# The layer norm's inverse square root: by ScalarE's Sqrt and VectorE's reciprocal, or by VectorE alone

## The chip, the cores and the metric

The kernel runs on 8 cores of one Trainium2 chip. Each core has five engines that work on their own instruction streams and meet through semaphores: TensorE (PE, with its weight loads PEld), VectorE (DVE), ScalarE (ACT), GpSimd (POOL) and SyncE (SP). Every core works on its own, without exchange: two cores share one sequence of the batch, both compute the first block for all of its 512 tokens, and each does the second block for two of the four tiles of 128 queries. The metric is the time on the device of the slowest core, in microseconds, as a median over runs.

## What is computed

Two transformer blocks, each with attention and a feed-forward part side by side, behind a layer norm. Of the reference, cut to what matters here:

```python
def _layernorm(x, axis=-1, eps=1e-05):
    m = jnp.mean(x, axis=axis, keepdims=True)
    v = jnp.var(x, axis=axis, keepdims=True)
    return (x - m) / jnp.sqrt(v + eps)

x = L0_attn_hidden_states                     # (4, 512, 128)
xn = _layernorm(x, axis=-1)
x = x + _L0_attn_ref(xn, ...) + _L0_ffn_ref(xn, ...)   # windowed and class attention; 16 experts, top 4
xn = _layernorm(x, axis=-1)
x = x + _L1_attn_ref(xn, ...) + _L1_ffn_ref(xn, ...)   # causal attention; ternary weights
```

## The kernel before

The 512 tokens of a core lie as `TT` = 4 tiles of 128 partitions by 128 channels. Nothing is scheduled by a program: each engine's stream is written out by hand in its own block, in the order in which it runs, and an instruction that waits holds up all that stands behind it on its engine.

The first block begins when `x_in` has arrived. VectorE takes the statistics of four tiles (L607, L596) into `mv` (mean and variance), adds EPS to the variance (`ve`, L598), makes `rstd` = 1/sqrt(`ve`) with `inv_sqrt`, and writes the four tiles of `xn` (L602). TensorE transposes them (L977) into PSUM, ScalarE copies them to `xn_t`. `xn_t` feeds the class attention (L990, L992), the router's logits (L984 to L995) and the expert loop. ScalarE's stream at this place is: three DMA issues, the copy `w_h` of the first expert's weights (it waits for `w_f` to arrive), the copy `xn_t`, the class keys (L438), the Exp of the gates (L440), the Exp of the class scores (L443). Then 16 steps over the experts run, with the windowed attention woven in.

The second block begins with TensorE adding the expert sum and the attention into four PSUM tiles (L1218) and VectorE taking their statistics as they come (L850), `ve`, `inv_sqrt` and `xn` as above. While VectorE is at it, TensorE does `KEEP_UP` = 16 matmuls on constants (L1221, two passes each), written to hold its clock up, and then waits for each tile of `xn` to transpose it (L1224) and to pick the core's own query tiles (L1230). ScalarE copies the transposed tiles out of PSUM to `x2_t` (which lies in `att_t`), and TensorE projects keys, values and queries from it (L1241, L1244).

`inv_sqrt` works by VectorE alone: from the bits of `ve` a shift and a subtraction from the constant 0x5F3759DF give a first estimate, and three rounds of Newton's iteration, three instructions each, refine it. All are on 128x4 elements, one column for each tile, and `link` makes each wait for the one before. Before a change of function ScalarE needs another table; `bring_table` has it loaded early, by a 1x1 ACTIVATE on `table`, so that the load doesn't stand between a wait and its work. `copy` is an ACTIVATE with Copy, which works with any table. The names of the two functions that use `rstd` are `statistics` and `norm`.

Of the kernel before, what the change touches and what calls it, by code (L numbers as in the profile page):

```python
# [7 lines left out]
F32 = mybir.dt.float32  # L8
F32R = mybir.dt.float32r
BF16 = mybir.dt.bfloat16  # L10
U16 = mybir.dt.uint16
I32 = mybir.dt.int32
U32 = mybir.dt.uint32
ACT = mybir.ActivationFunctionType
AX = mybir.AxisListType
# [5 lines left out]
P = 128  # L21
B, S, D = 4, 512, 128
TT = S // P
# [19 lines left out]
VW = HD + 1  # L43
EPS = 1e-5
SCALE = 1.0 / math.sqrt(HD)
MAGIC = 0x5F3759DF

# [51 lines left out]
def build(nc, t):  # L101

    with ExitStack() as ctx:
        def sb(name, shape, dt=F32):
            return ctx.enter_context(nc.sbuf_tensor(name, shape, dt))
# [4 lines left out]
        def sems(names):  # L110
            return [sem(n) for n in names.split()]
# [20 lines left out]
        table = sb("table", [1, 2])  # L132
# [20 lines left out]
        st = sb("st", [P, TT, 6])  # L153
        mv = sb("mv", [P, TT, 2])
        ve, rstd, nt_a, xsq = (sb(n, [P, TT]) for n in ("ve", "rstd", "nt_a", "xsq"))
        bits = sb("bits", [P, TT], I32)


        rout_g = sb("rout_g", [P, 2, E])
# [79 lines left out]
        w1_arrived = [sem(f"w1_arrived{n}") for n in range(WBUF)]  # L239
        w2_arrived = [sem(f"w2_arrived{n}") for n in range(WBUF)]  # L240

        (zeroed, nat_zeroed, dv, xn_ready, xnT_full, xnT_done, split_done, routg_ready, logits_full, gsub_ready, gexp_done,
         dense_ready, gT_full, gT_done, qc_full, qblk_ready, kc_full, kc_done, sc_full, cmax_ready,
         cexp_done, pcls_ready, pT_full, pT_done, cpre_full, cpre_done, cv_full, cctx_ready, co_full, co_done, abs_ready,
         gam_full, tern_ready, q1_ready) = sems(
            "zeroed nat_zeroed dv xn_ready xnT_full xnT_done split_done routg_ready logits_full gsub_ready gexp_done "
            "dense_ready gT_full gT_done qc_full qblk_ready kc_full kc_done sc_full cmax_ready "
            "cexp_done pcls_ready pT_full pT_done cpre_full cpre_done cv_full cctx_ready co_full co_done abs_ready "
            "gam_full tern_ready q1_ready")
# [45 lines left out]
        def queries(tile):  # L295
            return QT if tile < NQ - 1 else LAST
# [4 lines left out]
        def nat_view(u):  # L301
            n, _, _, m = NATS[u]
            return bank(NAT_BANK + u % 2).rearrange("p (m w) -> p m w", m=m)
# [112 lines left out]
        def _(act):  # L416
            def copy(out, in_):
                return nc.scalar.activation(out, in_, ACT.Copy)  # L418
# [4 lines left out]
                          ).then_inc(wloc_arrived, 16)  # L423


            def high_w1(e):
                act.wait_ge(w1_arrived[e % WBUF], 16 * (e // WBUF + 1))
                if e >= 2:

                    act.wait_ge(h_full, (e - 1) * FC)  # L430
                copy(w1_h[:, e % 2, :], w1_f[:, e % WBUF, :]).then_inc(w1_high, 1)

            high_w1(0)
            act.wait_ge(xnT_full, 1)
            copy(xn_t[:, WIN:WIN + S], bank(MISC)).then_inc(xnT_done, 1)
# [7 lines left out]
            nc.scalar.activation(p_cls, ps[0:32, S_BANK + 1, :], ACT.Exp, bias=cstat[:, 0:1],  # L443
                                 accum_out=cstat[:, 1:2]).then_inc(cexp_done, 1)

            def bring_table(func):

                n = bring_table.count = bring_table.count + 1
                act.wait_ge(zeroed, 1)
                if n >= 2:  # L450
                    act.wait_ge(table_in, n - 1)
                nc.scalar.activation(table[:, 1:2], table[:, 0:1], func).then_inc(table_in, 1)  # L452

            bring_table.count = 0
            bring_table(ACT.Gelu)

            def gelu(s, f):
# [29 lines left out]
            for s in range(E):  # L487
                u = s - FIRST_SLOT
                if 0 <= u < UNITS0:
                    bring_table(ACT.Exp)  # L490
                    act.wait_ge(t_full, u + 1)
                    if u >= 2:
                        act.wait_ge(pv_full, u - 1)
                    n = queries(u // 2)
                    nc.scalar.activation(prob[:, u % 2, 0:2 * GH * n].rearrange("p (i c) -> p i c", i=GH),  # L495
                                         quad()[:, :, 0:2 * n], ACT.Exp, scale=SCALE).then_inc(exp_done, 1)
                    bring_table(ACT.Gelu)
                gelu(s, 0)
                gelu(s, 1)
                if s + 1 < E:  # L500
                    high_w1(s + 1)
                chore(CHORES.get((s, 0)))
                if s in (1, 2):
                    half = s - 1
                    for n in range(2):
                        act.wait_ge(stackT_full, half * 4 + n + 1)
                        copy(q_st[:, 2 * half + n, :], ps[:, S_BANK + n, :]).then_inc(stack_act, 1)
                gelu(s, 2)
                if 2 <= u < UNITS0 and u % 2 == 0:
                    context(u // 2 - 1)  # L510
                chore(CHORES.get((s, 1)))
                gelu(s, 3)
                if u == UNITS0 - 1:
                    context(NQ - 1)
                chore(CHORES.get((s, 2)))
# [3 lines left out]
            act.wait_ge(att_written, 1)  # L519
            act.wait_ge(co_done, 1)  # L520
            copy(att_t[:, 0:1], out_cls[:, :]).then_inc(att_done, 1)
            bring_table(ACT.Exp)
            act.wait_ge(tern_ready, 2)
            copy(q1_r[:, :], q1[:, 0, :]).then_inc(q1_ready, 1)


            act.wait_ge(x2T_full, 1)
# [45 lines left out]
        def _(dve):  # L573
            v = nc.vector
            done = [0]

            def link(ins):

                done[0] += 1
                ins.then_inc(dv, 1)  # L580
                dve.wait_ge(dv, done[0])

            def inv_sqrt(y, var, tmp, seed):
                link(v.tensor_scalar(seed, var.bitcast(I32), 1, None, ALU.logical_shift_right))
                link(v.tensor_scalar(seed, seed, -1.0, float(MAGIC), ALU.mult, ALU.add))
                for n in range(3):
                    y0 = seed.bitcast(F32) if n == 0 else y
                    link(v.tensor_tensor(tmp, y0, y0, ALU.mult))
                    link(v.scalar_tensor_tensor(out=tmp, in0=tmp, scalar=-0.5, in1=var, op0=ALU.mult, op1=ALU.mult))
                    link(v.scalar_tensor_tensor(out=y, in0=tmp, scalar=1.5, in1=y0, op0=ALU.add, op1=ALU.mult))  # L590

            def statistics():

                mean, var, tmp, total = mv[:, :, 0], mv[:, :, 1], nt_a[:, :], ve[:, :]
                for i in range(TT):
                    ins = v.bn_aggr(mv[:, i, :], st[:, i, :])  # L596
                link(ins)
                link(v.tensor_scalar(total, var, EPS, None, ALU.add))  # L598
                inv_sqrt(rstd[:, :], ve[:, :], nt_a[:, :], bits[:, :])

            def norm(src, i):
                return v.tensor_scalar(xn[:, i, :], src[:, i, :], mv[:, i, 0:1], rstd[:, i:i + 1], ALU.subtract, ALU.mult)  # L602
# [3 lines left out]
            for i in range(TT):  # L606
                ins = v.bn_stats(st[:, i, :], x_in[:, i, :])  # L607
            link(ins)
            statistics()
            for i in range(TT):  # L610
                norm(x_in, i).then_inc(xn_ready, 1)

# [6 lines left out]
                                        op0=ALU.mult, op1=ALU.mult))  # L619
# [220 lines left out]
            for i in range(TT):  # L840
                part = slice(i * P, (i + 1) * P)
                v.scalar_tensor_tensor(out=prod[:, (E - 1) % 2, part], in0=bank(Y_BANK)[:, part], scalar=b2[:, E - 1:E],
                                       in1=gate_b[:, (E - 1) % (2 * GATE_GROUP), part], op0=ALU.add, op1=ALU.mult
# [3 lines left out]
            y = ps[:, S_BANK:S_BANK + TT, 0:D]  # L847
            for i in range(TT):
                dve.wait_ge(yT_full, i + 1)
                ins = v.bn_stats(st[:, i, :], y[:, i, :])  # L850
            link(ins)
            statistics()
            for i in range(TT):
                norm(y, i).then_inc(xn2_ready, 1)

# [626 lines left out]
```

## Time and profile before

| | us |
|---|---|
| median of 3 runs | 222.8 (222.51 to 223.09) |
| the profiled execution | 221.93 |
| its span on the slowest core (core 3) | 220.1 |
| TensorE busy in the span | 207.2 (94%) |
| VectorE busy | 141.0 (64%) |
| ScalarE busy | 124.5 (57%), of it 33.4 in 26 table loads |
| share of the chain that ended last | TensorE 87%, VectorE 7%, issue 3%, DMA 2% |

The span runs from the first to the last instruction of a core; the profiled execution's time has 1.83 us around it. The shares of busy time say how much an engine does, not which of its work the end waits for: for that the chain of waits is read, which goes back from the last instruction to what released it. The granted clock is the one that the chip let TensorE have, as a share of 2.4 GHz; its lower level is 1.2 GHz.

### The profile page before, as it was taken

Reading aid. Unit: us, or ns where it says so; the run is one execution under the profiler, and the core shown is the slowest. Engines: PE = TensorE matmul, PEld = TensorE weight load, DVE = VectorE, ACT = ScalarE, POOL = GpSimd, SP = SyncE. Lnnn points to the kernel's source line nnn. Section 1 sums busy time; section 2 is a strip of 40 time slices with the busy share of each in tenths; the row PEclk is TensorE's granted clock in tenths of the full one; section 3 lists DMA queues with packets and bytes.
Section 4 is the critical chain, followed back from the end, with each engine's and each line's share of the span. In section 5 each row is a group of like instructions: output and inputs, shape, how many; then the busy total and the mean of one; then the engine's idle time right before and its main releaser. Section 6 shows DMA issues by size and latency. Waiting matters only on the chain.

```text
span 220.1 us, 3664 instructions; the slowest of 8 cores (213.8 to 220.1 us)
## 1 busy us (share of the span) xinstructions
PE 207.2 (94%) x1356; PEld 133.9 (61%) x1356; DVE 141.0 (64%) x359; ACT 124.5 (57%) x192; POOL 42.6 (19%) x52
## 2 busy tenths in 40 slices
PE   8569999899999999999999999999999899899993
PEld 8446876575566666666666755665658876543332
DVE  0836786467677867866876776566546978686012
ACT  2013755458878878779679688683701250073750
POOL 7020201213224223322422332242200000000000
PEclk9955999999999999999999999999999999999999
DMA  4798074212207303307212023010000000000000
GB/s 114 125 334 325 7 279 165 82 19 81 95 8 271 105 3 95 96 4 262 87 36 95 15 83 97 0 51 1 0 0 3 0 0 0 3 0 0 0 4 24
DMA packets 7206, 16.35 MB, mean 74 GB/s; under 512 B 899, under 2 KB 1924, under 8 KB 6676
## 3 DMA queue, kind: packets, MB, share of 16 engines
q1 hardware_dynamic: 6724, 15.50, 21.0%
q10 hardware_dynamic: 464, 0.61, 1.7%
q8 instruction: 11, 0.18, 0.3%
q14 instruction: 7, 0.06, 0.1%
HBM read 15.94 MB, written 0.16 MB: 73 GB/s over the span
## 4 chain that ended last, share of the span: by engine, by line
PE 87%; DVE 7%; issue 3%; DMA 2%; DVEq 0%
PE ps L1051 21%; PE ps L1027 7%; PE ps L1029 7%; PE ps L1028 7%; PE ps L1279 3%; PE ps L1118 3%; PE ps L1315 3%; PE ps L1327 3%; DMA x_in<-in_x 2%; PE ps L1156 2%; PE ps L1046 2%; PE ps L1142 2%; PE ps L1281 2%; PE ps L1115 2%; PE ps L1138 2%
## 5 line engine op out<-in xcount | busy, mean ns | idle before, releaser
L463 ACT ACTIVATE hid_f<-ps,cols 128x512 f32<-128x512 f32 x64 | 42.2, 678 | 32.3 <-PE ps L1029 32.2
L1051 PE MATMUL ps<-hid_f,w_f 128*128 128x512 f32 x98 | 51.4, 609 | 0.6 <-issue 0.5
L1027 PE MATMUL ps<-xh_t,w_l 128*128 128x512 f32 x64 | 39.8, 622 | 0.0
L398 POOL TENSOR_TENSOR w_l<-w_f,w_h 128x512 fp32r<-128x512 f32 x16 | 20.4, 1277 | 70.2 <-ACT w_h L418 70.2
L452 ACT ACT_TABLE_LOAD x26 | 33.4, 1283 | 0.5
L411 POOL TENSOR_TENSOR acc<-acc,prod 128x512 f32<-128x512 f32 x14 | 17.8, 1268 | 46.4 <-DVE prod L669 46.4
L1029 PE MATMUL ps<-xl_t,w_h 128*128 128x512 f32 x64 | 25.5, 398 | 0.0
L1028 PE MATMUL ps<-xh_t,w_h 128*128 128x512 f32 x64 | 25.5, 398 | 0.0
L1051 PEld LDWEIGHTS ps<-hid_f,w_f 128*128 128x128 f32 x98 | 17.0, 188 | 5.6 <-issue 2.5
L682 DVE TENSOR_TENSOR w_l<-w_f,w_h 128x128 fp32r<-128x128 f32 x15 | 18.7, 1248 | 0.5
L911 DVE TENSOR_REDUCE mx<-ps 128x1 f32<-128x512 f32 (+1 forms) x24 | 15.6, 686 | 5.0 <-PE ps L1281 4.5
L1027 PEld LDWEIGHTS ps<-xh_t,w_l 128*128 128x128 f32 x64 | 12.3, 193 | 10.3 <-issue 8.8
L1028 PEld LDWEIGHTS ps<-xh_t,w_h 128*128 128x128 f32 x64 | 12.4, 194 | 8.1 <-issue 7.4
L669 DVE SCALAR_TENSOR_TENSOR prod<-ps,cols,gate_b 128x512 f32<-128x512 f32 x14 | 10.5, 751 | 9.5 <-PE ps L1048 9.5
L770 DVE TENSOR_REDUCE mx<-ps 96x8 f32<-96x1024 f32 (+1 forms) x12 | 14.2, 1183 | 1.1 <-PE ps L1118 1.1
L1029 PEld LDWEIGHTS ps<-xl_t,w_h 128*128 128x128 f32 x64 | 12.2, 190 | 2.9
L418 ACT ACTIVATE w_h<-w_f 128x512 fp32r<-128x512 f32 x16 | 9.8, 615 | 7.1 <-DMA w_f<-in_w 7.1
L790 DVE STREAM_TRANSPOSE turned<-ps 128x192 f32<-128x192 f32 (+1 forms) x12 | 4.3, 361 | 12.7 <-PE ps L1156 12.7
L566 ACT ACTIVATE prob<-ps 128x1024 f32<-128x1024 f32 x6 | 6.0, 1024 | 10.6 <-PE ps L1315 6.7
L1279 PE MATMUL ps<-k_st,q_st 128*128 128x512 f32 x24 | 11.3, 483 | 0.0
L695 DVE TENSOR_TENSOR hid_l<-hid_f,hid_h 128x512 fp32r<-128x512 f32 x15 | 10.4, 692 | 0.5
L495 ACT ACTIVATE prob<-ps 128x768 f32<-128x768 f32 (+1 forms) x12 | 8.9, 740 | 1.3
(234 smaller groups left out, 332.9 us busy)
## 6 DMA issues: line engine op xcount, KB each, us to landing
w_f<-in_w SPq DMA_DIRECT2D x32, 256.0 KB, 2.9
gate_b<-gates_scratch SPq DMA_DIRECT2D x4, 1024.0 KB, 6.7
cb<-in_c_b SPq DMA_DIRECT2D x1, 960.0 KB, 10.6
wts<-in_wts SPq DMA_DIRECT2D x1, 672.0 KB
turns<-in_c_rope SPq DMA_DIRECT2D x1, 512.0 KB, 10.9
x_in<-in_x SPq DMA_DIRECT2D x1, 256.0 KB, 4.6
wt_loc<-in_wt_loc ACTq DMA_DIRECT2D x1, 256.0 KB, 5.7
wt_cls<-in_wt_cls SPq DMA_DIRECT2D x1, 256.0 KB, 10.1
```

The costliest lines, as they stand in the source:

```text
L398: g.tensor_tensor(w1_l[:, e % 2, :], w1_f[:, e % WBUF, :], w1_h[:, e % 2, :].bitcast(F32), ALU.subtract).then_inc(w1_ready, 1)
L411: g.tensor_tensor(acc[:, :], acc[:, :], prod[:, (s - 2) % 2, :], ALU.add).then_inc(acc_done, 1)
L452: nc.scalar.activation(table[:, 1:2], table[:, 0:1], func).then_inc(table_in, 1)
L463: ins = nc.scalar.activation(hid_f[:, u % RING, :], bank(H_BANK + u % 2), ACT.Gelu, bias=b1[:, u:u + 1])
L682: ins = v.tensor_tensor(w2_l[:, s % 2, k * P:(k + 1) * P], w2_f[:, s % WBUF, f * P:(f + 1) * P], w2_h[:, s % 2, k * P:(k + 1) * P].bitcast ...
L770: link(v.tensor_reduce(mx[0:n, p, 0:2 * GH], quad()[0:n, :, 0:2 * P].rearrange("p i (a k) -> p i a k", k=P), AX.X, ALU.max, negate=True))
L911: v.tensor_reduce(mx[:, n, :].rearrange("p (g k) -> p g k", g=G)[:, g, k:k + m], nat_view(u), AX.X, ALU.max, negate=True).then_inc(max1_do ...
L1027: mm(dst, w1_l[:, s % 2, fs], xh_t[:, :], start=True, stop=False)
L1028: mm(dst, w1_h[:, s % 2, fs], xh_t[:, :], start=False, stop=False)
L1029: mm(dst, w1_h[:, s % 2, fs], xl_t[:, :], start=False, stop=True).then_inc(h_full, 1)
L1051: mm(bank(Y_BANK), w2_f[:, s % WBUF, f * P:(f + 1) * P], hid_f[:, u % RING, :], start=f == 0, stop=f == FC - 1).then_inc(chunk_done, 1)
L1279: mm(dst, q1_st[:, n, g * P:(g + 1) * P], k1_st[:, kv:kv + m, 0:w], start=True, stop=False, skip_group_check=True)
```

## The change

`inv_sqrt` no longer starts from bits. VectorE writes `ve` and raises `var_ready`; ScalarE takes its square root into `sd` and raises `root_done`; VectorE takes the reciprocal of `sd` and does one round of Newton's iteration on it. This is done at both normalisations. ScalarE gets `square_root`, which brings the table of Sqrt, waits for the variance and takes the root. Its first call stands at the head of ScalarE's work, before `high_w1(0)`. The second stands behind the copy of `q1_r`, and the `bring_table(ACT.Exp)` that stood ahead of that copy now stands behind the root. The definition of `bring_table` only moves up.

```diff
+            def square_root(round_):
+                bring_table(ACT.Sqrt)
+                act.wait_ge(var_ready, round_)
+                nc.scalar.activation(sd[:, :], ve[:, :], ACT.Sqrt).then_inc(root_done, 1)
+
+            square_root(1)
+
             def high_w1(e):
...
             copy(att_t[:, 0:1], out_cls[:, :]).then_inc(att_done, 1)
-            bring_table(ACT.Exp)
             act.wait_ge(tern_ready, 2)
             copy(q1_r[:, :], q1[:, 0, :]).then_inc(q1_ready, 1)
+            square_root(2)
+            bring_table(ACT.Exp)
...
-            def inv_sqrt(y, var, tmp, seed):
-                link(v.tensor_scalar(seed, var.bitcast(I32), 1, None, ALU.logical_shift_right))
-                link(v.tensor_scalar(seed, seed, -1.0, float(MAGIC), ALU.mult, ALU.add))
-                for n in range(3):
-                    y0 = seed.bitcast(F32) if n == 0 else y
-                    link(v.tensor_tensor(tmp, y0, y0, ALU.mult))
-                    link(v.scalar_tensor_tensor(out=tmp, in0=tmp, scalar=-0.5, in1=var, op0=ALU.mult, op1=ALU.mult))
-                    link(v.scalar_tensor_tensor(out=y, in0=tmp, scalar=1.5, in1=y0, op0=ALU.add, op1=ALU.mult))
+            def inv_sqrt(y, var, tmp, root, round_):
+                dve.wait_ge(root_done, round_)
+                link(v.reciprocal(y, root))
+                link(v.tensor_tensor(tmp, y, y, ALU.mult))
+                link(v.scalar_tensor_tensor(out=tmp, in0=tmp, scalar=-0.5, in1=var, op0=ALU.mult, op1=ALU.mult))
+                link(v.scalar_tensor_tensor(out=y, in0=tmp, scalar=1.5, in1=y, op0=ALU.add, op1=ALU.mult))
...
-                link(v.tensor_scalar(total, var, EPS, None, ALU.add))
-                inv_sqrt(rstd[:, :], ve[:, :], nt_a[:, :], bits[:, :])
+                v.tensor_scalar(total, var, EPS, None, ALU.add).then_inc(var_ready, 1)
+                dve.wait_ge(var_ready, round_)
+                inv_sqrt(rstd[:, :], ve[:, :], nt_a[:, :], sd[:, :], round_)
```

In the rows of the order below, a name in brackets behind `waits` is a semaphore that the instruction waits for, and the line numbers of the changed kernel are other ones. VectorE at the second normalisation, before (the last three rows come once more):

```order
L598 TENSOR_SCALAR ve<-mv 128x4 [waits dv]
L584 TENSOR_SCALAR bits<-ve 128x4 [waits dv]
L585 TENSOR_SCALAR bits<-bits 128x4 [waits dv]
L588 TENSOR_TENSOR nt_a<-bits 128x4 [waits dv]
L589 SCALAR_TENSOR_TENSOR nt_a<-nt_a,ve 128x4 [waits dv]
L590 SCALAR_TENSOR_TENSOR rstd<-nt_a,bits 128x4 [waits dv]
L588 TENSOR_TENSOR nt_a<-rstd 128x4 [waits dv]
L589 SCALAR_TENSOR_TENSOR nt_a<-nt_a,ve 128x4 [waits dv]
L590 SCALAR_TENSOR_TENSOR rstd<-nt_a,rstd 128x4 [waits dv]
```

And the same place in the changed kernel:

```order
L603 TENSOR_SCALAR ve<-mv 128x4 [waits dv]
L592 RECIPROCAL rstd<-sd 128x4 [waits root_done,var_ready]
L593 TENSOR_TENSOR nt_a<-rstd 128x4 [waits dv]
L594 SCALAR_TENSOR_TENSOR nt_a<-nt_a,ve 128x4 [waits dv]
L595 SCALAR_TENSOR_TENSOR rstd<-nt_a,rstd 128x4 [waits dv]
L608 TENSOR_SCALAR xn<-ps,mv,rstd 128x128 [waits dv]
```

Eleven instructions between `ve` and `xn` have become four, and the first of them waits for ScalarE.

ScalarE at the second normalisation, before (`att_t<-ps,cols` is the attention's output, `q_r` the ternary weights, the last `att_t<-ps` the copy of the transposed x2):

```order
L518 ACTIVATE att_t<-ps,cols 128x512 [waits o_full]
L418 ACTIVATE att_t<-out_cls 128x1 [waits co_done,att_written]
L452 ACT_TABLE_LOAD [waits table_in]
L452 ACTIVATE table<-table 1x1 [waits zeroed]
L418 ACTIVATE q_r<-wts 128x512 [waits tern_ready]
L418 ACTIVATE att_t<-ps 128x512 [waits x2T_full]
```

And in the changed kernel:

```order
L524 ACTIVATE att_t<-ps,cols 128x512 [waits o_full]
L416 ACTIVATE att_t<-out_cls 128x1 [waits co_done,att_written]
L416 ACTIVATE q_r<-wts 128x512 [waits tern_ready]
L430 ACT_TABLE_LOAD [waits table_in]
L430 ACTIVATE table<-table 1x1 [waits zeroed]
L437 ACTIVATE sd<-ve 128x4 [waits var_ready]
L430 ACT_TABLE_LOAD [waits table_in]
L430 ACTIVATE table<-table 1x1 [waits zeroed]
L416 ACTIVATE att_t<-ps 128x512 [waits x2T_full]
```

The copy of `q_r` has moved ahead of the table load, and between it and the copy of x2 stand the root and two table loads in place of one.

ScalarE at the first normalisation, before:

```order
L418 ACT_TABLE_LOAD
L418 ACTIVATE w_h<-w_f 128x512 [waits w1_arrived0]
L418 ACTIVATE xn_t<-ps 128x512 [waits xnT_full]
L438 ACTIVATE prob<-ps,cols 128x512 [waits kc_full]
L440 ACTIVATE gate<-gate 128x16 [waits gsub_ready]
```

And in the changed kernel:

```order
L430 ACT_TABLE_LOAD
L430 ACTIVATE table<-table 1x1 [waits zeroed]
L437 ACTIVATE sd<-ve 128x4 [waits var_ready]
L416 ACTIVATE w_h<-w_f 128x512 [waits w1_arrived0]
L416 ACTIVATE xn_t<-ps 128x512 [waits xnT_full]
L453 ACTIVATE prob<-ps,cols 128x512 [waits kc_full]
L455 ACT_TABLE_LOAD
L455 ACTIVATE gate<-gate 128x16 [waits gsub_ready]
```

The root stands ahead of `w_h` and `xn_t`, and a table load that no line of the kernel asks for stands ahead of the gates' Exp, since the table that was loaded first is now another.

## Rows read from the trace of the kernel before

**Rows 1.** The cores: span and mean granted clock of TensorE, cores 0 to 5.

```profile
core 0: 218.8 us, clock 0.971
...
core 2: 213.8 us, clock 0.998
core 3: 220.1 us, clock 0.976
...
core 5: 216.9 us, clock 0.976
```

**Rows 2.** Chain of waits, second normalisation, core 3: start and length in us, engine, line.

```profile
163.07 1.13 DVE prod L842 x4
...
165.53 0.18 DVE ve L598
...
165.73 0.18 DVE bits L584
...
167.92 0.42 DVE xn L602
...
168.38 1.28 PE ps L1224 x4
```

**Rows 3.** Timeline there: start, length, engine, line, operation, [idle before, releaser].

```profile
164.47 3.65 PEld L1221 LDWEIGHTS ps<-ones 128*128 128x128 f32 x32
...
169.33 0.14 PEld L1224 LDWEIGHTS ps<-cf,xn 128*128 128x128 f32 x1 [0.18 <-DVE xn L602]
...
169.70 0.60 ACT L418 ACTIVATE att_t<-ps 128x512 f32<-128x512 f32 x1 [9.94 <-PE ps L1224]
```

**Rows 4.** Chain of waits in the expert loop: sixteen transposes that wait for nobody.

```profile
32.27 1.75 PE ps L1100 x16
```

**Rows 5.** Timeline of ScalarE ahead of the second normalisation.

```profile
157.75 1.28 ACT L452 ACT_TABLE_LOAD   x1
159.04 0.20 ACT L452 ACTIVATE table<-table 1x1 f32<-1x1 f32 x1
```

**Rows 6.** Timeline of the start, core 3.

```profile
10.60 0.63 ACT L418 ACTIVATE w_h<-w_f 128x512 fp32r<-128x512 f32 x1 [7.05 <-DMA w_f<-in_w]
...
11.13 0.58 ACT L418 ACTIVATE xn_t<-ps 128x512 f32<-128x512 f32 x1
...
11.85 1.00 DVE L624 CAST xh_t<-xn_t 128x512 fp32r<-128x512 f32 x1 [1.23 <-ACT xn_t L418]
12.80 0.66 PE L984 MATMUL ps<-rout_g,minus_ones 128*128 128x64 f32 x2 [2.24 <-issue]
...
16.55 0.69 ACT L438 ACTIVATE prob<-ps,cols 128x512 f32<-128x512 f32 x1 [4.84 <-PE ps L992]
...
18.77 0.17 DVE L640 TENSOR_TENSOR gate<-top 128x16 f32<-128x16 f32 x1
...
18.98 0.22 ACT L440 ACTIVATE gate<-gate 128x16 f32<-128x16 f32 x1 [1.74 <-DVE gate L640]
...
20.03 0.68 DVE L649 TENSOR_REDUCE cstat<-ps 32x1 f32<-32x512 f32 x1
...
20.82 0.18 DVE L652 RECIPROCAL gsum<-gsum 128x4 f32<-128x4 f32 x1
```

**Rows 7.** Timeline of the start, core 0.

```profile
9.87 0.60 ACT L418 ACTIVATE xn_t<-ps 128x512 f32<-128x512 f32 x1 [0.64 <-PE ps L977]
...
10.76 0.43 PE L984 MATMUL ps<-rout_g,minus_ones 128*128 128x64 f32 x2 [0.92 <-DVE rout_g L616]
```

**Rows 8.** TensorE from 8 to 24 us, cores 3 and 5: length, busy, granted clock.

```profile
core 3: us, PE busy (x), PEclk, DMA share, GB/s
8.00:24.00 16.00, 12.20 (x37) 0.68 0.81 247
...
core 5: us, PE busy (x), PEclk, DMA share, GB/s
8.00:24.00 16.00, 14.70 (x61) 0.79 0.67 219
```

More of the change, by code:

```diff
@@ L11 @@
 U16 = mybir.dt.uint16
-I32 = mybir.dt.int32
 U32 = mybir.dt.uint32
@@ L45 @@
 SCALE = 1.0 / math.sqrt(HD)
-MAGIC = 0x5F3759DF
 UNITS0 = 2 * NQ
@@ L155, in build @@
         ve, rstd, nt_a, xsq = (sb(n, [P, TT]) for n in ("ve", "rstd", "nt_a", "xsq"))
-        bits = sb("bits", [P, TT], I32)
+        sd = sb("sd", [P, TT])
         rout_g = sb("rout_g", [P, 2, E])
@@ L240, in build @@
         w2_arrived = [sem(f"w2_arrived{n}") for n in range(WBUF)]
-        (zeroed, nat_zeroed, dv, xn_ready, xnT_full, xnT_done, split_done, routg_ready, logits_full, gsub_ready, gexp_done,
+        (zeroed, nat_zeroed, dv, var_ready, root_done, xn_ready, xnT_full, xnT_done, split_done, routg_ready, logits_full, gsub_ready, gexp_done,
          dense_ready, gT_full, gT_done, qc_full, qblk_ready, kc_full, kc_done, sc_full, cmax_ready,
@@ L245, in build @@
          gam_full, tern_ready, q1_ready) = sems(
-            "zeroed nat_zeroed dv xn_ready xnT_full xnT_done split_done routg_ready logits_full gsub_ready gexp_done "
+            "zeroed nat_zeroed dv var_ready root_done xn_ready xnT_full xnT_done split_done routg_ready logits_full gsub_ready gexp_done "
             "dense_ready gT_full gT_done qc_full qblk_ready kc_full kc_done sc_full cmax_ready "
@@ L423, in _, with bring_table @@
                           ).then_inc(wloc_arrived, 16)
+            def bring_table(func):
+                n = bring_table.count = bring_table.count + 1
+                act.wait_ge(zeroed, 1)
+                if n >= 2:
+                    act.wait_ge(table_in, n - 1)
+                nc.scalar.activation(table[:, 1:2], table[:, 0:1], func).then_inc(table_in, 1)
+            bring_table.count = 0
+            def square_root(round_):
[3 more added lines that the diff above has]
+            square_root(1)
             def high_w1(e):
@@ L444, in _ @@
                                  accum_out=cstat[:, 1:2]).then_inc(cexp_done, 1)
[L446 to L454, printed above, removed]
             bring_table(ACT.Gelu)
@@ L581, in link, with statistics @@
                 dve.wait_ge(dv, done[0])
-            def inv_sqrt(y, var, tmp, seed):
-                link(v.tensor_scalar(seed, var.bitcast(I32), 1, None, ALU.logical_shift_right))
-                link(v.tensor_scalar(seed, seed, -1.0, float(MAGIC), ALU.mult, ALU.add))
-                for n in range(3):
-                    y0 = seed.bitcast(F32) if n == 0 else y
-                    link(v.tensor_tensor(tmp, y0, y0, ALU.mult))
-                    link(v.scalar_tensor_tensor(out=tmp, in0=tmp, scalar=-0.5, in1=var, op0=ALU.mult, op1=ALU.mult))
-                    link(v.scalar_tensor_tensor(out=y, in0=tmp, scalar=1.5, in1=y0, op0=ALU.add, op1=ALU.mult))
-            def statistics():
+            def inv_sqrt(y, var, tmp, root, round_):
[4 more added lines that the diff above has]
+                link(v.scalar_tensor_tensor(out=y, in0=tmp, scalar=1.5, in1=y, op0=ALU.add, op1=ALU.mult))
+            def statistics(round_):
                 mean, var, tmp, total = mv[:, :, 0], mv[:, :, 1], nt_a[:, :], ve[:, :]
@@ L608, in _ @@
             link(ins)
-            statistics()
+            statistics(1)
             for i in range(TT):
@@ L851, in _ @@
             link(ins)
-            statistics()
+            statistics(2)
             for i in range(TT):
```

## The prediction

> **What bounds the kernel now.** I read the spans of the cores first, since the time is that of the slowest core. They run from 213.8 to 220.1 us and differ mostly in the first 24 us: core 2 has the full clock throughout (mean 0.998) [rows 1], while over 8 to 24 us the mean granted clock is 0.79 on core 5 and 0.68 on core 3 [rows 8]. Then the chain of waits, around the two places where the changed code runs. At the second normalisation the chain leaves TensorE and lies wholly on VectorE from 163.07 to 168.38: the products, the statistics, `ve` at 165.53, eleven small links from 165.73 on, and the first `xn` at 167.92 [rows 2]. Every one of these links delays the end. Behind it the chain is back on TensorE with the four transposes. The reader is to see in [rows 3] what TensorE does meanwhile: its keep-up matmuls (32 weight loads, 164.47 to 168.12) end only 0.26 us before the first transpose of `xn`. For the first normalisation I read the timeline of the start [rows 6, 7].
>
> **What the change removes at the second normalisation.** Before: `bits` starts at 165.73 and `xn` at 167.92, so eleven links take 2.19 us, 0.20 each [rows 2]. After: the root on ScalarE, then a reciprocal and three links on VectorE. The four links: the reciprocal of 128x4 takes 0.18 [rows 6] and 0.02 to the next, as the links do, so 4 x 0.20 = 0.80. The detour over ScalarE is not in the trace. I build it from three rows. VectorE to ScalarE: `gate` ends at 18.77 + 0.17 = 18.94 and ScalarE starts at 18.98, 0.04 [rows 6]. The ACTIVATE itself: 0.20 for the 1x1 `table`, 0.22 for 128x16 [rows 5, 6]; I take 0.20. ScalarE to VectorE: `xn_t` ends at 11.71 and the waiting cast starts at 11.85, 0.14 [rows 6]. Sum 0.38, less the 0.02 that stood between `ve` and `bits`: 0.36. So `xn` starts 2.19 - 0.80 - 0.36 = 1.03 us earlier, at 166.89.
> Bounds of the detour: 0.24 if the hand-overs cost no more than two gaps of 0.02, and 0.87 if a root took as long as the 0.69 ACTIVATE of 128x512 [rows 6] with both hand-overs. The row nearest in size is the small ACTIVATE, so I keep 0.38.
>
> **What of that reaches TensorE.** Not all. The keep-up matmuls are 16 as before, they start with the last product, and nothing moves them: TensorE is free at 168.12. The four `xn` would be ready at 168.38, 168.70, 169.01 and 169.33 less 1.03, that is at 167.35 to 168.30. The transposes then no longer pace themselves by VectorE (0.32 apart) but stand back to back, 0.11 each by the sixteen of L1100 in 1.75 us [rows 4]: the fourth starts at 168.12 + 3 x 0.11 = 168.45 to 168.46 in place of 169.33. **Saving 0.87 us.** Of the 1.03, 0.16 is spent waiting for keep-up matmuls. Bounds: 1.03 if the keep-up work gives way, and 0.63 if the 0.25 us idle that stood ahead of the first transpose stays (168.37 + 0.33 = 168.70). I take 0.87, since VectorE's semaphores are long up by then.
> Next late: nothing but TensorE's own queue. ScalarE's copy of x2 (0.60 from 169.70) and TensorE's next matmuls both hang on those transposes and shift with them [rows 3]. What follows them moves by the same 0.87.
>
> **What the change adds on ScalarE there.** Two table loads in place of one, each with the little ACTIVATE that brings it: 1.28 + 0.20 [rows 5]. The copy of `q_r` (128x512, as `w_h` with its 0.63 [rows 6]) now stands ahead of the first of them, so the square root's table is in by 157.75 + 0.63 + 1.48 = 159.9, and `ve` needs it at 165.70: 5.8 us of cover. `q_r` itself comes one load earlier, which nobody waits for. The Exp table, loaded at 157.75 before, now comes after the root, 165.94 to 167.42. Queued behind it is the copy of x2, due at 169.70 - 0.87 = 168.83: 1.4 us of cover. If the cover were gone, each us would count in full, since L1241 waits for that copy.
> On the price of a switch the rows show the load at 157.75 for 1.28 and the next ACTIVATE at 159.04, where the load ends [rows 5]. The Trainium skill (ScalarE: Activation LUTs, What ACT_TABLE_LOAD costs) states about 1280 ns for the load and 1380 ns of drain, 2.66 us for each switch to another set. By that figure, an estimate, Exp would be ready at about 168.8, level with the copy, and the saving would still be 0.87 but with no cover; this trace shows the load without the drain.
>
> **The first normalisation.** VectorE's part is again 1.03 shorter, and the first table load only changes its table. But on the slow cores nothing takes the gain. On core 3, ScalarE first copies `w_h`, which waits for the weights until 10.60, and only behind it `xn_t` at 11.13; TensorE then waits until 12.80 at L984, long after `xn_t` (11.71) [rows 6]. No semaphore of another engine is shown for that wait; L984 needs `rb`, which is issued behind the first expert's weights, so I read it as a transfer. `xn` ready 1.03 earlier moves neither. Saving 0. The moved `square_root(1)` stands ahead of `w_h` in ScalarE's queue and ends by about 7, against 10.60. It also takes Exp out of the first table, so a new load stands ahead of `gate`: 17.24 (L438's 16.55 + 0.69) to 18.54, needed at 18.98 [rows 6]. Cover 0.4 us, and behind it more, for VectorE is in `cstat` until 20.71 before it wants the gates. Cost 0. On core 0 it is otherwise: there `xn_t` starts at 9.87, by the transposes, and L984 at 10.76 follows VectorE [rows 7]; that core gains up to 1.03, but it is not the slowest.
>
> **The sum.** The profiled execution took 221.93, its span 220.1 and 1.83 around it. 220.1 - 0.87 = 219.2, and 221.1 with the 1.83. That execution lies 0.87 under the median of 222.8; on the median's scale the forecast is 222.8 - 0.87 = **221.9 us**. A measurement of this kernel tells about 0.3% from no change, 0.67 us: the forecast is only 0.2 us beyond that.
>
> **The rivals.**
> 1. *The first normalisation is on the path too.* If in the timed runs the slowest core is of core 0's kind, `xn_t` and L984, which follow the transposes and VectorE there, come up to 1.03 earlier, and half of that if `w_h` or a transfer is next. 222.8 - 0.87 - 0.5 to 1.03: 220.9 to 221.4. For it: core 0's span is only 1.3 us under the slowest. Against: the slowest core of the profile is of the other kind. 13%.
> 2. *The detour is dear.* With the 0.87 of the upper bound, `xn` is only 0.54 earlier and the keep-up matmuls no longer matter: 222.3, too little to be told from no change. For it: a root is not in the trace, nor a VectorE wait for a small ACTIVATE. Against: all rows of the parts are short. 14%.
> 3. *The clock, slower than before.* On core 3 TensorE idles 2.24 us between the transposes of `xn` and L984, and its clock is low after that (0.68 as a mean, so some 10 of the 16 us at 1.2 GHz) [rows 6, 8]. With `xn` earlier and L984 where it was, the idle time grows to 3.3. If a slow core stayed low longer for that, the price is that of one step between the patterns of [rows 1, 8]: 216.9 at a mean of 0.79, 220.1 at 0.68, 3.2 us. 222.8 - 0.87 + 3.2 = 225.1. It decides where a core's mean over 8 to 24 us falls well below 0.68. Against: core 3 idles there already and is low for it, the matmuls from 12.80 on stand where they stood, and what moves is one us of transposes that lies before the fall. 6%.
> 4. *The tables are not hidden.* Should a load start only once `ve` is there, 1.48 joins the path: 222.8 - 0.87 + 1.48 = 223.4. The built order has each load ahead of the waiting ACTIVATE and without its wait. 4%.
>
> **How the numbers follow.** The forecast has 60% (221.8 to 222.2 by the bounds of the transposes), the rivals 13, 14, 6 and 4, and 3% stay for what I don't see. The range: rival 1's upper part to rival 2 with some of the scatter of the runs (0.6 us between the three before), **221.0 to 222.7**; out of it are rivals 3 and 4 and the rest of 1. Faster by over 0.3% (below 222.13): 50 of the forecast's 60 and rival 1, 0.63. Within 0.3%: the forecast's other 10, rival 2, and half of rival 4 and of the rest, 0.28. Slower: 0.09.
>
> **What would show it.** At the second normalisation: ScalarE's root about 0.04 after `ve`, 0.2 long; the reciprocal 0.38 after the end of `ve`; `xn` 1.36 after the start of `ve` in place of 2.39; the four transposes close together right behind the last keep-up matmul; ScalarE's Exp load ended more than 1 us before its copy of x2. At the start on the slowest core: `xn` earlier by 1.0, `w_h`, `xn_t` and L984 where they were, `gate` not later. The forecast is wrong if the slow cores' L984 moves, if their granted clock over 8 to 24 us changes, or if the transposes still wait for VectorE.

## The result, and the profile after

| | before | after |
|---|---|---|
| median of 20 runs | 222.74 us | 222.19 us |
| ratio after/before | | 0.9964, 95% interval 0.9949 to 0.9980 |
| the profiled execution, its span | 221.93, 220.1 | 221.69, 219.9 |
| VectorE, ScalarE busy | 141.0, 124.5 us | 138.8, 127.9 us |

The ratio leaves out the executions in which the cores of one half of the chip ran longer at a lower clock; by it the kernel is faster by 0.36%, that is 0.80 us, between 0.45 and 1.14 us. The medians of the two alone differ by 0.55 us. The forecast was 0.87 us less.

The page of the kernel after, slowest core (6), in its parts 1 (busy us, share, instructions) and 4 (the chain by engine):

```profile
span 219.9 us, 3660 instructions; the slowest of 8 cores (213.7 to 219.9 us)
...
PE 207.0 (94%) x1356; PEld 134.7 (61%) x1356; DVE 138.8 (63%) x345; ACT 127.9 (58%) x198; POOL 42.6 (19%) x52
...
PE 88%; DMA 5%; DVE 3%; issue 2%; SPq 1%; DVEq 0%
```

VectorE's share of the chain fell from 7% to 3%. Where it went shows the chain of waits at the second normalisation, core 6, against [rows 2]:

```profile
163.79 0.36 DVE prod L848
...
165.46 3.57 PE ps L1227 x32
169.04 0.44 PE ps L1230 x4
169.47 0.89 PE ps L1236 x8
```

The statistics, the links and `xn` are gone from it. The chain now stays on TensorE, in the keep-up matmuls, and the four transposes take 0.44 us instead of 1.28. The timeline of the same place, against [rows 3]:

```profile
165.19 3.65 PEld L1227 LDWEIGHTS ps<-ones 128*128 128x128 f32 x32
...
166.25 0.17 DVE L603 TENSOR_SCALAR ve<-mv 128x4 f32<-128x4 f32 x1
166.45 0.20 ACT L437 ACTIVATE sd<-ve 128x4 f32<-128x4 f32 x1 [6.31 <-DVE ve L603]
166.67 1.28 ACT L430 ACT_TABLE_LOAD   x1
166.76 0.18 DVE L592 RECIPROCAL rstd<-sd 128x4 f32<-128x4 f32 x1 [0.34 <-ACT sd L437]
...
167.56 1.37 DVE L608 TENSOR_SCALAR xn<-ps,mv,rstd 128x128 f32<-128x128 f32 x4
167.97 0.20 ACT L430 ACTIVATE table<-table 1x1 f32<-1x1 f32 x1
168.76 0.47 PEld L1230 LDWEIGHTS ps<-cf,xn 128*128 128x128 f32 x4
169.20 0.97 PEld L1236 LDWEIGHTS ps<-turns,xn 128*128 128x128 f32 x8
...
169.51 0.60 ACT L416 ACTIVATE att_t<-ps 128x512 f32<-128x512 f32 x1 [1.34 <-PE ps L1230]
```

From `ve` to the first `xn` it is 167.56 - 166.25 = 1.31 us, where [rows 2] have 2.39. The end of the matter for TensorE is the start of the weight loads that follow the four transposes (L1230 before, L1236 after, `turns,xn`). From `ve` to there it was 3.81 us and is 169.20 - 166.25 = 2.95: **0.86 us less, on each of the eight cores within 0.02**. From there to the end of the span the cores took 50.78 to 51.22 us before and 50.70 to 51.05 after (means 50.96 and 50.86), which is no change beyond their scatter.

So by the medians more was gained there than in the whole kernel; the interval of the ratio alone would still hold 0.86. But a loss can be seen in the trace, at the end of the expert loop. The timeline there, first core 3 of the kernel before:

```profile
157.07 0.40 PE L1048 MATMUL ps<-hid_l,w_h 128*128 128x512 f32 x1
157.56 0.75 DVE L669 SCALAR_TENSOR_TENSOR prod<-ps,cols,gate_b 128x512 f32<-128x512 f32 x1 [1.14 <-PE ps L1048]
```

and core 6 of the kernel after:

```profile
157.44 0.40 PE L1054 MATMUL ps<-hid_l,w_h 128*128 128x512 f32 x1
158.28 0.75 DVE L675 SCALAR_TENSOR_TENSOR prod<-ps,cols,gate_b 128x512 f32<-128x512 f32 x1 [1.52 <-PE ps L1054]
```

and the chain of waits of the kernel after, same core:

```profile
157.84 0.89 PE ps L1214 x8
158.73 0.41 issue
159.13 2.81 PE ps L1057 x6
```

This is the last of the 14 products that VectorE takes in the expert loop. Before, it starts 157.56 - 157.47 = 0.09 us after the matmul that it waits for; after, 158.28 - 157.84 = 0.44. TensorE's next matmuls (L1051, now L1057) need the bank that this product empties, so its wait on the chain is 0.41 us where it was 0.05. In both kernels they start 0.10 us after the product's end. The distance from the 13th of these products to the 14th is 7.39 to 7.41 us before and 7.74 to 7.76 after, on cores with a full and with a low clock. From the first product to `ve` at the second normalisation it is 117.45 us before and 117.78 after (means of the eight cores, each within 0.07 of them), so nothing else between these two points moved. The loss is 0.33 to 0.35 us; I take 0.34 and call it the late product. -0.86 + 0.34 = -0.52 us, beside the 0.55 by which the medians differ. What is ahead of the first product (41.8 to 48.1 us before, 42.2 to 48.5 after) differs more from core to core than all of this.

### The profile page after: what moved, and what is told of

Same layout as the page of the kernel before. It is cut to its first block, busy times and chain, and to the rows that moved or that the text cites. A ratio compares the mean times of both kernels' runs of the same rounds, so it can differ in the third digit from the quotient of the medians.

```text
span 219.9 us, 3660 instructions; the slowest of 8 cores (213.7 to 219.9 us)
## 1 busy us (share of the span) xinstructions
PE 207.0 (94%) x1356; PEld 134.7 (61%) x1356; DVE 138.8 (63%) x345; ACT 127.9 (58%) x198; POOL 42.6 (19%) x52
## 4 chain that ended last, share of the span: by engine, by line
PE 88%; DMA 5%; DVE 3%; issue 2%; SPq 1%; DVEq 0%
PE ps L1057 21%; PE ps L1033 7%; PE ps L1035 7%; PE ps L1034 7%; DMA wt_cls<-in_wt_cls 5%; PE ps L1285 3%; PE ps L1124 3%; PE ps L1321 3%; PE ps L1333 3%; PE ps L1162 2%; PE ps L1052 2%; PE ps L1148 2%; PE ps L1287 2%; PE ps L1121 2%; PE ps L1144 2%; PE ps L1227 2%
## 5 line engine op out<-in xcount | busy, mean ns | idle before, releaser
L469 ACT ACTIVATE hid_f<-ps,cols 128x512 f32<-128x512 f32 x64 | 42.2, 678 | 32.3 <-PE ps L1035 32.3
L1057 PE MATMUL ps<-hid_f,w_f 128*128 128x512 f32 x98 | 51.4, 609 | 0.9 <-issue 0.9
L1057 PEld LDWEIGHTS ps<-hid_f,w_f 128*128 128x128 f32 x98 | 17.0, 188 | 5.9 <-issue 2.9
L1285 PE MATMUL ps<-k_st,q_st 128*128 128x512 f32 x24 | 11.3, 483 | 0.0
```

The source lines that it names most:

```text
L469: ins = nc.scalar.activation(hid_f[:, u % RING, :], bank(H_BANK + u % 2), ACT.Gelu, bias=b1[:, u:u + 1])
L1057: mm(bank(Y_BANK), w2_f[:, s % WBUF, f * P:(f + 1) * P], hid_f[:, u % RING, :], start=f == 0, stop=f == FC - 1).then_inc(chunk_done, 1)
L1285: mm(dst, q1_st[:, n, g * P:(g + 1) * P], k1_st[:, kv:kv + m, 0:w], start=True, stop=False, skip_group_check=True)
```

## The experiments

All kernels start from the kernel after, except where it is said. Ratios are to the kernel before on the same chip. The two halves of the change alone came first.

**second_only**: the first normalisation by bits as before, the second by the root.

```diff
-            square_root(1)
-            square_root(2)
+            square_root(1)
+                if round_ != 2:
+                    link(v.tensor_scalar(total, var, EPS, None, ALU.add))
+                    inv_sqrt_bits(rstd[:, :], ve[:, :], nt_a[:, :], bits[:, :])
+                    return
```

> The root by ScalarE at the second normalisation alone; the first is done from bits as before. My theory: the whole gain is here. From `ve` to TensorE's query picks 2.95 us (3.81 before, 2.95 in the changed kernel), total 0.87 us under the kernel before, 0.4%. Rival (the first normalisation carries part of it): less than 0.4 us of total gain here, the rest in the run with the first alone.

Measured: 222.36 against 222.94 us, ratio 0.9981 (0.9957 to 1.0005), too wide to tell the theory from the rival. `ve` to the weight loads 2.95, as after.

**first_only**: the reverse, with `bring_table(ACT.Exp)` back ahead of `q1_r`.

```diff
+            bring_table(ACT.Exp)
             act.wait_ge(tern_ready, 2)
             copy(q1_r[:, :], q1[:, 0, :]).then_inc(q1_ready, 1)
-            square_root(2)
-            bring_table(ACT.Exp)
...
+                if round_ != 1:
+                    link(v.tensor_scalar(total, var, EPS, None, ALU.add))
+                    inv_sqrt_bits(rstd[:, :], ve[:, :], nt_a[:, :], bits[:, :])
+                    return
```

> The root by ScalarE at the first normalisation alone; the second from bits as before, with the Exp table loaded at its old place. My theory: `xn` comes 1.07 us earlier, but on the slow cores the copy `xn_t` and the router's first matmul stay where the transfers put them: no difference in total (within 0.2 us), `ve` to picks 3.81. Rival (first normalisation on the path): 0.5 to 1.0 us faster. Rival (clock): a mean granted clock below 0.68 over 8 to 24 us on some core, and up to 3 us slower.

Measured: 223.68 us, ratio 1.0026 (1.0001 to 1.0052): slower, where the prediction had a cost of 0. `ve` to the weight loads is 3.81, as before. Its slowest core was also low for longer than the others (0.59 over 8 to 24 us, span 222.2), so on one core the clock behaved as the third rival has it. That the earlier `xn` did it is not shown.

Next came the number of Newton's rounds, which changes two things at once: how early `xn` is, and how many instructions VectorE has in its stream.

**no_round**: no round at either place (this leaves Newton's iteration out; `rstd` is the plain reciprocal of the root). **two_rounds**: the same three lines twice.

```diff
-                link(v.tensor_tensor(tmp, y, y, ALU.mult))
-                link(v.scalar_tensor_tensor(out=tmp, in0=tmp, scalar=-0.5, in1=var, op0=ALU.mult, op1=ALU.mult))
-                link(v.scalar_tensor_tensor(out=y, in0=tmp, scalar=1.5, in1=y, op0=ALU.add, op1=ALU.mult))
```

> The changed kernel without the round of Newton's iteration (the reciprocal of the root is used as it is): three links of VectorE less at each normalisation, 0.59 us. My theory: at the second, the sixteen keep-up matmuls set when TensorE comes to the transposes, so `xn` starts 0.72 us after `ve` in place of 1.31 and the picks still start 2.95 us after `ve`; total as the changed kernel, 0.8 us under the kernel before. Rival (TensorE waits for VectorE): picks 2.36 us after `ve` and 0.59 us more gain.

> The changed kernel with a second round of Newton's iteration: three links more, 0.59 us, at each normalisation. My theory: 0.22 us of it falls under the keep-up matmuls, so `xn` starts 1.90 us after `ve`, the picks 3.32 us after `ve` (0.37 later than the changed kernel), total 0.5 us under the kernel before. Rival (each link counts in full): picks 3.54 us after `ve`.

Measured: no_round 222.06 us, ratio 0.9958 (0.9934 to 0.9982); two_rounds 222.45, ratio 0.9981 (0.9956 to 1.0006). Neither has the late product. The timeline of no_round, core 1:

```profile
166.08 0.17 DVE L600 TENSOR_SCALAR ve<-mv 128x4 f32<-128x4 f32 x1
...
166.81 1.37 DVE L605 TENSOR_SCALAR xn<-ps,mv,rstd 128x128 f32<-128x128 f32 x4
...
168.60 0.47 PEld L1227 LDWEIGHTS ps<-cf,xn 128*128 128x128 f32 x4
...
169.04 0.97 PEld L1233 LDWEIGHTS ps<-turns,xn 128*128 128x128 f32 x8
```

`xn` is 0.73 after `ve`, 0.58 earlier than in the kernel after, and the weight loads are at 169.04 - 166.08 = 2.96, no earlier at all. Behind the keep-up matmuls an earlier `xn` is worth nothing. With two rounds `xn` is at 1.90 and the transposes wait for it again: the weight loads are at 3.33.

**keep_13** takes the cover itself away, 13 keep-up matmuls for 16:

```diff
-KEEP_UP = 16
+KEEP_UP = 13
```

> The changed kernel with 13 keep-up matmuls in place of 16: 0.68 us less of them. My theory: they end before `xn` is there, so TensorE follows VectorE again and the picks start 2.73 us after `ve` in place of 2.95; 0.2 us less in total than the changed kernel, about 1.1 under the kernel before. Rival (the matmuls hold the clock): a lower granted clock behind 168 us and a longer time from the picks to the end than 50.9 us.

Measured: 221.78 against 222.22 us, ratio 0.9979 (0.9964 to 0.9993). The timeline, core 7:

```profile
165.40 2.98 PEld L1227 LDWEIGHTS ps<-ones 128*128 128x128 f32 x26
...
166.46 0.17 DVE L603 TENSOR_SCALAR ve<-mv 128x4 f32<-128x4 f32 x1
...
169.19 0.14 PEld L1230 LDWEIGHTS ps<-cf,xn 128*128 128x128 f32 x1 [0.18 <-DVE xn L608]
169.20 1.03 PEld L1236 LDWEIGHTS ps<-turns,xn 128*128 128x128 f32 x8
```

The transposes pace themselves by `xn` again and the weight loads are at 169.20 - 166.46 = 2.74: the cap was worth 0.21 us. The stretch from there to the end stayed as long (50.7 to 51.1), so the keep-up matmuls taken away were not missed. In the time, 0.2 us is too small for the intervals to show.

**late_tables** was to put the Sqrt table's load behind the wait for `ve`:

```diff
-                bring_table(ACT.Sqrt)
                 act.wait_ge(var_ready, round_)
+                bring_table(ACT.Sqrt)
```

> The changed kernel, but ScalarE waits for the variance first and brings the table of Sqrt only then, at both normalisations. Theory: the 1.48 us of a load and its small ACTIVATE join the path at the second, `xn` 2.79 us after `ve`, picks 4.21 us after `ve`, 1.26 later than in the changed kernel, so 0.4 us slower than the kernel before. At the first nothing on the slow cores. If a switch also cost a drain of 1.38 us, the picks would start 5.6 us after `ve`.

Measured: 221.85 us, ratio 0.9984 (0.9973 to 0.9994). The timeline of ScalarE, core 5:

```profile
158.79 1.28 ACT L430 ACT_TABLE_LOAD   x1
...
166.60 0.20 ACT L430 ACTIVATE table<-table 1x1 f32<-1x1 f32 x1 [6.52 <-DVE ve L603]
166.71 0.19 ACT L437 ACTIVATE sd<-ve 128x4 f32<-128x4 f32 x1
```

The load still runs at 158.79, long before `ve`: in the built kernel it runs ahead of the wait, right behind the copy of `q_r`, and only the little ACTIVATE came behind it. That one costs 0.09 (`xn` at 1.41). The experiment thus did not do what it was made for, and what an uncovered load costs was not measured.

**early_small** tests my reading of the slow start. The 0.1 KB of `rb` and the class query's weights `wt_cls` are sent between the two halves of the first expert's weights instead of behind them. **before_early** has the same edit on the kernel before.

```diff
+                if e == 0:
+                    sp.dma_start(rb[:, :], t["rb"].rearrange("(a n) -> a n", a=1)).then_inc(rout_arrived, 16)
+                    sp.dma_start(wt_cls[:, :], t["wt_cls"]).then_inc(wcls_arrived, 16)
...
             weights(0)
-            sp.dma_start(rb[:, :], t["rb"].rearrange("(a n) -> a n", a=1)).then_inc(rout_arrived, 16)
-            sp.dma_start(wt_cls[:, :], t["wt_cls"]).then_inc(wcls_arrived, 16)
```

> The changed kernel with SyncE issuing rb and wt_cls ahead of the first expert's second weights, which are not wanted before some 29 us. My reading of the start (TensorE's wait of 2.24 us at the router's first matmul is for the transfer of rb, and the next for wt_cls): on the slow cores the router's first matmul and the class query come 1 to 2 us earlier, total 0.5 to 2 us less. If the wait is for something else, they stay at 11.7 to 13.3 us and nothing changes.

> The same reordering of transfers on the kernel before. Theory: as much gain as in the changed kernel, less what the first normalisation, now nearer the path, is worth: the difference between this kernel and the reordered changed one is 0.87 us if `xn_t` is still set by the copy `w_h` or a transfer, and up to 1.9 us if it follows VectorE on the slowest core.

Measured: early_small 220.79 us, ratio 0.9936 (0.9919 to 0.9952), the fastest median of the study; before_early 221.33, ratio 0.9956 (0.9942 to 0.9971). First the timeline of the start of the kernel after, core 6, against [rows 6]:

```profile
10.11 0.63 ACT L416 ACTIVATE w_h<-w_f 128x512 fp32r<-128x512 f32 x1 [3.95 <-DMA w_f<-in_w]
10.65 0.58 ACT L416 ACTIVATE xn_t<-ps 128x512 f32<-128x512 f32 x1
...
12.50 0.41 PE L990 MATMUL ps<-rout_g,minus_ones 128*128 128x64 f32 x2 [3.91 <-issue]
```

then that of early_small, core 7, its slowest:

```profile
10.89 0.41 PE L991 MATMUL ps<-rout_g,minus_ones 128*128 128x64 f32 x2 [1.95 <-issue]
...
12.94 0.38 PE L997 MATMUL ps<-xn_t,wt_cls 128*128 128x1 f32 x2 [1.28 <-DMA wt_cls<-in_wt_cls]
```

The router's first matmul follows the transfers: `rb` is the only one it waits for. On the four slow cores of the kernel after (1, 2, 4, 6) it starts at 11.3 to 13.3 us, here on all cores at 8.2 to 10.9. TensorE's granted clock over 8 to 24 us (the number behind the counts) is 0.68 on the slowest core of the kernel after and 0.79 here, and no core of early_small was below 0.79:

```profile
8.00:24.00 16.00, 12.04 (x37) 8.02 (x35) 7.18 (x32) 6.98 (x12) 1.26 (x1) 0.68 0.82 242
```

```profile
8.00:24.00 16.00, 12.77 (x56) 9.09 (x55) 8.28 (x34) 7.22 (x12) 2.22 (x2) 0.79 0.83 243
```

The difference between the medians of early_small and before_early, 0.54 us, is the whole change again, measured where the start is another: 0.86 - 0.34 = 0.52. The intervals of the two ratios overlap, so by the times alone it is not certain.

At this point I had two halves whose times did not add up to the whole very well, and the late product seen in some kernels and not in others. So the three were taken once more on one chip: **first_again**, **second_again** and **changed_again** have the edits of first_only, second_only and the kernel after.

> The kernel with the root by ScalarE at the first normalisation alone, once more, on the same chip as the next two. In its first measurement it was 0.26% slower than before, where I expected no difference. If the first normalisation's earlier `xn` does harm (the clock, or ScalarE's new table load), it is 0.2 to 0.4% slower here too, and the kernel with the second alone is faster than the changed one by as much. If that was the scatter of the start from run to run, this one is within 0.15% of before and the changed kernel and the one with the second alone are within 0.2% of each other.

> The kernel with the second normalisation alone, once more, for the same question. Harm at the first: 0.6% faster than before (0.87 us and some), the changed kernel less. No harm: 0.4% faster, as the changed kernel.

> The changed kernel itself on the same chip as the two parts. Parts that add up: its gain is the sum of the two others' within 0.2%. From `ve` to the picks 2.95 us on every core.

| kernel | median us | ratio (95%) | `ve` to weight loads | late product | the two terms, us |
|---|---|---|---|---|---|
| before | 222.29 | 1 | 3.81 | no | 0 |
| second_again | 221.40 | 0.9964 (0.9951 to 0.9976) | 2.95 | no | -0.86 |
| changed_again | 221.97 | 0.9986 (0.9978 to 0.9995) | 2.95 | yes | -0.86 + 0.34 |
| first_again | 223.48 | 1.0047 (1.0030 to 1.0064) | 3.81 | yes | +0.34 |

The second half alone is better than both, by 0.57 us in the medians. The order is as the two terms say, and the late product is in both kernels that take the first root by ScalarE. By the ratios the two halves, -0.36% and +0.47%, add up to +0.11%, and the whole has -0.14%: 0.25% apart, a little beyond the 0.2% expected. And the mean span of all cores in all runs does not have this order: second_again 0.51 us under before, changed_again 0.54 under, first_again 0.51 over; more cores of second_again had a low clock (mean 0.976 against 0.978). The 0.34 us rests on the distances in the traces, and the medians only agree with it. Its row in first_only, core 1, and then in second_only, core 0:

```profile
158.51 0.39 PE L1069 MATMUL ps<-hid_l,w_h 128*128 128x512 f32 x1
159.35 0.75 DVE L690 SCALAR_TENSOR_TENSOR prod<-ps,cols,gate_b 128x512 f32<-128x512 f32 x1 [1.52 <-PE ps L1069]
```

```profile
157.79 0.39 PE L1068 MATMUL ps<-hid_l,w_h 128*128 128x512 f32 x1
158.28 0.75 DVE L689 SCALAR_TENSOR_TENSOR prod<-ps,cols,gate_b 128x512 f32<-128x512 f32 x1 [1.17 <-PE ps L1068]
```

first_again lost more than 0.34 us (its median 1.19 over that of before). In its profiled execution all that is behind the first product is accounted for: 117.81 us to `ve`, 3.81 to the weight loads, 50.90 to the end, against 117.45, 3.81 and 50.96 before. So the surplus lies ahead of the first product, where the cores differ by 6.4 us among themselves. What makes it stays open.

**both_gains** puts early_small and keep_13 together.

> The changed kernel with 13 keep-up matmuls and with rb and wt_cls sent ahead of the first expert's second weights: the two gains found so far in one kernel. If they add: 0.6% (transfers, as measured for the changed kernel alone with them) and 0.1% (0.22 us of keep-up) under the kernel before, 0.7% in all, about 221.0 to 221.4; picks 2.73 us after `ve`.

Measured: 221.35 against 222.29 us, ratio 0.9942 (0.9920 to 0.9964), so no better than early_small alone within the intervals. The weight loads are at 2.73, as in keep_13, and the late product is there.

**What makes the product late.** Nothing in VectorE's work of that place differs between the kernels. What differs is how many instructions VectorE has run by then: against the kernel before, 7 fewer with the root at the first normalisation, 10 fewer in no_round, 4 fewer in two_rounds. The transfers show what hangs on that count. On the DMA queue for instructions, q14, each core has seven packets of 0.01 MB, some 15 to 60 us apart; the view does not say whose instructions a packet carries. The view of the transfers (packets, MB, share of the engines) of two stretches, first core 3 of the kernel before, from 152.2 to 152.3:

```profile
q14 instruction: 1, 0.01, 34.3%
```

then core 6 of the kernel after, from 158.9 to 159.0:

```profile
q14 instruction: 1, 0.01, 26.1%
```

Before has none from 156 to 162, after has none from 150 to 156. On all eight cores of each of the 14 kernels the packet stands thus to the start of the last product:

| kernels | VectorE instructions fewer | packet, from the start of the product | late product |
|---|---|---|---|
| before, before_early, second_only, second_again | 0 | 5.07 to 5.31 us ahead | no |
| two_rounds | 4 | 4.93 to 5.18 ahead | no |
| after, changed_again, keep_13, late_tables, early_small, both_gains, first_only, first_again | 7 | 0.64 to 0.95 behind | yes |
| no_round | 10 | 3.31 to 3.60 behind | no |

All 112 cores fit, though the cores of one kernel reach this place up to 7.6 us apart: it is the count that matters and not the time. Three instructions more or three fewer at the start of the kernel move the packet, and with it the delay is gone from the product: no_round, core 1,

```profile
157.63 0.40 PE L1051 MATMUL ps<-hid_l,w_h 128*128 128x512 f32 x1
158.12 0.75 DVE L672 SCALAR_TENSOR_TENSOR prod<-ps,cols,gate_b 128x512 f32<-128x512 f32 x1 [1.14 <-PE ps L1051]
```

and two_rounds, core 3:

```profile
159.05 0.75 DVE L678 SCALAR_TENSOR_TENSOR prod<-ps,cols,gate_b 128x512 f32<-128x512 f32 x1 [1.14 <-PE ps L1057]
```

In no_round the delay is not gone from the stream. It has moved by the three instructions. Behind the product VectorE's stream has a wait, the addition to `acc`, and a second wait, for TensorE's last output. This second wait stands three places behind the product. The view of its line (ns), core 6 of the kernel after and then core 1 of no_round:

```profile
L845 DVEq EVENT_SEMAPHORE  x1: 3166/3166/3166, 160.6 to 160.6; - x1
```

```profile
L842 DVEq EVENT_SEMAPHORE  x1: 2805/2805/2805, 160.8 to 160.8; - x1
```

The work around the wait is the same distance apart in both (from the start of the addition to the start of the next `prod`, 163.79 - 160.54 and 163.63 - 160.38, is 3.25 us), so the wait of no_round is 0.36 us shorter because it begins 0.36 us later. On every core of no_round it takes 2.81 us and begins 0.40 after the addition, on every core of the other 13 kernels 3.15 to 3.17 and 0.04. And in no_round the packet follows the start of this wait by 0.65 to 0.94 us, as it follows the late product elsewhere.

So shown is a delay of 0.36 us at one place of VectorE's stream, with a packet 0.64 to 0.95 us behind it. The number of instructions ahead decides on what it falls. On the product it costs 0.34 us, since TensorE waits for it; on a wait of 3 us, three places on, it costs nothing. The packet starts after the delayed instruction, so that did not wait for this packet. That VectorE's instructions come in pieces, that the delay is the step from one piece to the next and the packet the sending for another, is how I read it. The kernels with 0 and 4 fewer have the packet while `w_l` is at work, and no delay to be seen there; that the step is hidden behind that work is argued.

## Why the prediction was right and where it was not

**The detour.** Forecast 0.38 us from the end of `ve` to the reciprocal, measured 166.76 - 166.42 = 0.34. VectorE to ScalarE took 0.03, the root 0.20, ScalarE to VectorE 0.11. The small ACTIVATE was the right row to take for it, and rival 2 (a dear detour) fell. `xn` came 1.08 us earlier, forecast 1.03.

**What reaches TensorE.** Forecast 0.87, measured 0.86. The reason holds too: no_round shows that 0.58 us more of an earlier `xn` gives nothing, two_rounds that 0.59 us less is felt, and keep_13 that the matmuls on constants are what caps it.

**The tables.** The root's load had run long before. The Exp load ended at 166.67 + 1.28 = 167.95, the little ACTIVATE at 168.17, and the copy of x2 started at 169.51: 1.34 us of cover, forecast 1.4. The copy followed the transposes and nothing else. The Trainium skill (ScalarE: Activation LUTs, What ACT_TABLE_LOAD costs) has 1380 ns of drain with the load; here the load starts 0.02 us after the root's end (166.65) and the next ACTIVATE 0.02 after the load's, at 167.97. The measurement decides, and rival 4 fell.

**The first normalisation, saving 0.** On the slow cores that held: `xn` was early (7.08), while `w_h`, `xn_t` and L990 (12.50) stayed behind the transfers, and early_small showed that L990 follows `rb`. Rival 1 needed a slowest core on which they do not wait; in the profile it was not so. The gain of up to 1.03 us that the prediction gave to the other cores is not to be seen in these traces: from the first instruction to the first product, the core with the full clock took 41.78 us before (core 2) and 42.18 after (core 5), one execution each.

**The first normalisation, cost 0: this is the step that failed.** The prediction added its cost from what stands beside the changed code, the table load ahead of `gate` and the place of `square_root(1)`. At that spot it is indeed nothing. On core 6, a slow one, the load was over at 18.09 and ScalarE still waited 0.44 us for VectorE's `gate`,

```profile
16.81 1.28 ACT L455 ACT_TABLE_LOAD   x1
18.53 0.22 ACT L455 ACTIVATE gate<-gate 128x16 f32<-128x16 f32 x1 [0.44 <-DVE gate L646]
```

and on core 5, with the full clock, the load ended 0.3 us too late,

```profile
12.53 1.28 ACT L455 ACT_TABLE_LOAD   x1
13.32 0.18 DVE L646 TENSOR_TENSOR gate<-top 128x16 f32<-128x16 f32 x1
13.82 0.21 ACT L455 ACTIVATE gate<-gate 128x16 f32<-128x16 f32 x1
```

which `cstat` hid, for from the start of `prob` to the first GELU it is 5.66 us on a core with the full clock both before and after. The cost came some 140 us later: 0.34 us by the late product, since the count of VectorE's instructions changed. The sum should have been 222.8 - 0.87 + 0.34 = 222.3, not 221.9. No part of the working looked at the length of the stream.

**The total.** That the ratio of this measurement gives 0.80 us, near the 0.87 of the forecast, is in part luck. The same kernel measured again (changed_again) gave 0.9986, 0.31 us. The two terms make 0.52, a ratio of 0.9977, and the two intervals (0.9949 to 0.9980, 0.9978 to 0.9995) meet next to it.

**The clock.** Over 8 to 24 us the slowest core had 0.68 before and after. Rival 3 decided nothing in the kernel after; one core of first_only (0.59) is the only one far below that.

## What to carry to other kernels

A shorter chain on one engine is worth only as much as the next cover leaves: here the keep-up matmuls, read from two rows, gave the saving to 0.01 us. When a median says less than the place itself shows, measure distances between fixed points of the trace on all cores: those at the two places of this change repeated to 0.03 us here, where medians of the same kernel on different chips moved by 0.7, and they led to a loss at the other end of the loop. And an edit changes where all later instructions of its engine fall: after a change of a stream's length, look at each product or copy that TensorE waits for.

## What was not expected of the hardware

VectorE can start an instruction 0.35 us late (0.44 us after what it waits for instead of 0.09) at a place where a packet of the instruction queue follows 0.64 to 0.95 us behind. Which instruction it is depends on the count of instructions ahead, 7 fewer being bad and 4 or 10 fewer harmless; with 10 fewer the same 0.36 us fell on a wait three places further on. In late_tables a table load that the code puts behind a wait ran 7.8 us ahead of the work that the wait released (158.79 against 166.60). And 0.1 KB sent behind the first weights held the first router matmul back (12.50 us on the slowest core, 10.89 with it sent earlier); sending it earlier gained 0.44% on the kernel before. The best version tried is the changed kernel with that edit, 220.79 us; the same edit with the root at the second normalisation alone was not run; by the terms above, as an estimate, it would be another 0.34 us better.
